# An attention stage with six instead of seven SBUF slots for transposed probabilities

## The chip, the cores and the metric

The program runs on one core of a Trainium2 chip. The metric is device microseconds of that core for one execution, from the first to the last instruction of the program and what the launch adds around it. Time before: 2432.88 us, the median of three runs from 2427.23 to 2445.01.

## The reference

The network has two layers over x of 8 x 512 x 128 (batches, tokens, width). Only the attention of layer 0 is touched. It has 16 heads of width 8, a bias that depends on the head and on the distance of two tokens, a softmax over 512 keys, and the product with the values:

```python
proj = jnp.einsum('bld,ed->ble', x, w_in)
k_, v_, q_ = (proj[..., :d], proj[..., d:2 * d], proj[..., 2 * d:])
bias = tisa_bias(kernel_offsets, kernel_amplitudes, kernel_sharpness, l)
logits = jnp.einsum('bhld,bhmd->bhlm', q, k) * scale + bias[None]
attn = jax.nn.softmax(logits, axis=-1)
out = jnp.einsum('bhlm,bhmd->bhld', attn, v)
```

After it come a mixture of experts (layer 0), a gated delta attention and a second mixture of experts (layer 1), with layer norms and gates between them.

## The kernel before

`network` runs `layer0`, `delta1` and `experts1` one after the other, with a barrier of all engines between stages. Layer 0's attention is `attention0`. Each engine has its own instruction stream there, written out by hand, and the streams are kept together by counting semaphores. An engine works strictly through its own stream: an instruction that waits holds up all that stands behind it.

The work is cut into units. One unit is one head and one tile of 128 rows of queries (or, after the transposition, of keys) by 512. Four heads of a group make a round R of four units; a group has 4 rounds (`LT`), a batch 4 groups, and so a batch takes 16 rounds and the stage 8 x 16 = 128 rounds, with some more at the end. A unit goes through six steps:

1. scores, L696: TensorE multiplies queries and keys of the four heads of round R into the PSUM banks `pS`.
2. score, L477: VectorE adds the bias `Tb`, keeps the extreme of each row in `nmax` and writes the sum to `Pr`. It signals `b_s`.
3. expo, L567: ScalarE takes the exponential in place. It signals `b_exp`.
4. transposes, L710: four rounds later TensorE transposes the unit into one of two PSUM banks `pT`, bank m % 2, and signals `b_pt`. It first waits until unit m-2 has left that bank.
5. evac: the transposed unit is copied from `pT` into slot m % NPS of the SBUF tile `PT`. VectorE copies the even units (L486, signal `b_evd`), ScalarE the odd ones (L574, signal `b_eva`). Before it overwrites the slot, the copy waits on `b_pv` for the product that read it last.
6. values, L724: TensorE multiplies `PT` with the values `vp` into `pO`, and signals `b_pv`.

With m = 4(R-4) for the first unit that is transposed in round R, the streams of one round are:

- TensorE: transposes m and m+1; scores of the four heads of round R, each of which waits for the scoring pass of the same head a round earlier; transposes m+2 and m+3; values of units m-4 to m-1; the misc work of the round.
- VectorE: evac m; two scoring passes; evac m+2; two scoring passes; the misc work.
- ScalarE: in every fourth round first `take` (L580, copy of `pO` to `oT`); evac m+1; two exponentials; evac m+3; two exponentials; the misc work.

The misc work shares the one PSUM bank `pM` and stands at fixed positions p = R % 16: T (turn the tokens for the router) at p = 0, r (router logits and arg max) at 1, o (an output group: reciprocal, gate, residual; L438 to L445) at 2, 6, 10 and 14, t and c (turn the next batch's tokens; ranks) at 3, q (query projection, copied by ScalarE) at 4, 7, 11 and 13, k (key projection, copied by VectorE, L396) at 5, 8, 12 and 15, v at 9. Beside it VectorE has a normalization at p = 2 (L386), moments at p = 7 (L451 to L458) and two small operations at p = 9, and ScalarE a square root with its table load at p = 8 (L560). `take` stands at the head of rounds with p = 1, 5, 9 and 13. `misc("c")` stands on TensorE ahead of the scores of round p = 3, and writes `pM`, so that it waits for the o work of round p = 2.

`NPS` is used at the shape of `PT`, in the two copies and in `values`. `wmod`, the modulation weights of the start, lies in the first three slots before the rounds begin.

Of the kernel before, what the change touches and what calls it, by code (L numbers as in the profile page):

```python
# [106 lines left out]
def attention0(nc, g, a, wr, LG, mx, slot):  # L107
# [10 lines left out]
    with Stage(nc, ["s_par", "s_c", "s_wl", "s_wm", "s_x0", "s_x1", "s_id", "s_silu", "s_cT", "s_cTs", "s_mc",  # L118
# [19 lines left out]
        hT = r.sb("hT", [D, L])  # L138
        Pr = r.sb("Pr", [P, 2 * HG, LT, L])
        nmax = r.sb("nmax", [P, 2 * HG, LT])  # L140
        NPS = 7
        PT = r.sb("PT", [P, NPS, L])
        oT = r.sb("oT", [P, 2, L])
        rec = r.sb("rec", [P, LT, HG])
# [72 lines left out]
        with nc.Block() as block:  # L217
# [92 lines left out]
            def _(dve):  # L310
# [69 lines left out]
                def normed(b):  # L380

                    if b:
                        dve.wait_ge(r["b_mm"], USE[("t", b - 1)] + 1)
                    for t in range(LT):
                        n = b * LT + t
                        last = V.tensor_scalar(xh[:, t, :], xt(n), mv[:, n, 0:1], rstd[:, n:n + 1],  # L386
                                               ALU.subtract, ALU.mult)
                    last.then_inc(r["b_xn"], 1)
# [92 lines left out]
                def evac(m):  # L481

                    dve.wait_ge(r["b_pt"], m + 1)
                    if m >= NPS:
                        dve.wait_ge(r["b_pv"], m - NPS + 1)
                    V.tensor_copy(PT[:, m % NPS, :], pT[m % 2][:, :]).then_inc(r["b_evd"], 1)  # L486
                normed(0)
# [40 lines left out]
            def _(act):  # L528
# [41 lines left out]
                def evac(m):  # L570
                    act.wait_ge(r["b_pt"], m + 1)
                    if m >= NPS:
                        act.wait_ge(r["b_pv"], m - NPS + 1)
                    A_(PT[:, m % NPS, :], pT[m % 2][:, :], ACT.Copy).then_inc(r["b_eva"], 1)  # L574
# [370 lines left out]
def layer0(nc, g, a, later):  # L945

    sb = lambda n, sh, d=F32: later.enter_context(nc.sbuf_tensor(n, sh, d))
    pr = sb("pr", [P, CK * CK // 4])
    xo = sb("xo", [P, D])
    LG = pr[:, 0:NT * E0].rearrange("p (n e) -> p n e", e=E0)  # L950
    mx = xo[:, 0:NT]
    wr = sb("wr", [D, E0])
    slot = sb("slot", [P, NT], I32)
    with nc.sbuf_tensor("MODB0", [P, B, 3, D], F32) as rows0:
        g["MODB"] = rows0
        attention0(nc, g, a, wr, LG, mx, slot)
    w = dict(pr=pr, xo=xo, Wqk=sb("Wqk", [D, 2 * KD]), Wcv=sb("Wcv", [D, KS, VD]), Wz=sb("Wz", [D, VD]),
             Wo=sb("Wo", [P, VD // P, D]), cw=sb("cwq", [P, 8, KS]), hT=sb("hTa", [D, B, KS - 1 + L]),
             bT=sb("bT", [P, NCK, 2 * HV]), gT=sb("gT", [P, NCK, 2 * HV]), GC=sb("GC", [P, 2, NCK, 4, 4, 2]),
             sel=sb("sel", [P, P]), eps=sb("eps", [P, 2]), d32=sb("d32", [P, CK]), dtb=sb("dtb", [P, 1]),  # L960
             nA=sb("nA", [P, 1]), S=sb("S", [P, 4, 4, 2 * DK]), O=sb("O", [P, 2, 2, 512]), zs=sb("zs", [P, 2, 2, 512]))
    experts0(nc, g, a, LG, mx, slot, w)
    return w
# [1723 lines left out]
```

## Time and profile before

| | |
|---|---|
| time, median of 3 runs | 2432.88 us |
| time of the profiled execution | 2445.01 us |
| its span, first to last instruction | 2443.2 us |
| TensorE matmul busy | 2033.1 us (83%) |
| VectorE busy | 1815.0 us (74%) |
| ScalarE busy | 1465.4 us (60%) |
| GpSimd busy | 784.3 us (32%) |
| mean granted TensorE clock | 0.904 of full speed |

The profiled execution is the slowest of the three runs, 12.1 us above their median, and 1.8 us of it lie outside the span. Busy shares are means over stages of different kind; the matmuls are pipelined, so that a busy TensorE is not one at its peak. In the timeline each line is a start time, a duration, the engine, the line of the kernel, the operation with what it writes and reads, and the count of instructions merged into it; in brackets the idle time before it and what ended that. An engine may start its next instruction while the last one is still writing, so that a copy of 0.69 us is followed by the next instruction 0.60 us after its start.

### The profile page before, as it was taken

How to read it: one execution, taken by the hardware profiler on the slowest of the kernel's cores; microseconds unless marked ns; L12 is line 12 of the kernel's file. 1: busy time of each engine (PE TensorE's matmuls, PEld its weight loads, DVE VectorE, ACT ScalarE, POOL GpSimd, SP SyncE). 2: the span in 40 equal slices, each digit the busy share in tenths (PEclk: the TensorE clock that was granted, in tenths of full speed). 3: DMA queues.
4: the chain of work that ended last, by engine and by line, in shares of the span. 5: the costliest groups of instructions: out<-in, count | busy, mean ns of one | idle time of the engine just before them, and what ended most of it. 6: DMA issues, size and time to landing. Idle time of an engine off the chain costs nothing. (4 is left out here: it accounts for less than half of the span.)

```text
span 2443.2 us, 64355 instructions
## 1 busy us (share of the span) xinstructions
PE 2033.1 (83%) x25432; PEld 1273.3 (52%) x25432; DVE 1815.0 (74%) x4443; ACT 1465.4 (60%) x4032; POOL 784.3 (32%) x851
## 2 busy tenths in 40 slices
PE   6999999999985744888899989898888874869984
PEld 2545545545444622565556656666565553546552
DVE  5888888888872357988999998889999815663333
ACT  3787877777762243577777777777777571323221
POOL 0000010011003431344444444444444532005884
PEclk7999999999997976899999999999999985889997
DMA  6000000000005311000000000000000004334334
GB/s 242 1 1 10 6 10 5 6 10 5 10 5 141 90 42 30 11 13 13 13 14 14 13 4 19 9 13 14 13 14 4 5 5 125 93 93 104 45 44 91
DMA packets 110364, 85.57 MB, mean 35 GB/s; under 512 B 22430, under 2 KB 97858, under 8 KB 109936
## 3 DMA queue, kind: packets, MB, share of 16 engines
q1 hardware_dynamic: 96496, 68.31, 9.6%
q0 software_dynamic: 13568, 13.14, 3.3%
q8 instruction: 202, 3.31, 0.6%
q14 instruction: 98, 0.80, 0.1%
HBM read 59.22 MB, written 22.71 MB: 34 GB/s over the span
## 5 line engine op out<-in xcount | busy, mean ns | idle before, releaser
L567 ACT ACTIVATE Pr<-Pr,nmax 128x512 f32<-128x512 f32 x512 | 340.5, 714 | 126.6 <-DVE nmax L477 126.4
L477 DVE CUSTOM_DVE_ANT_0 Pr<-bank,Tb 128x512 f32<-128x512 f32 x512 | 331.3, 685 | 73.5 <-PE bank L696 72.8
L710 PEld LDWEIGHTS bank<-ident,Pr 128*128 128x128 f32 x2048 | 230.0, 143 | 183.6 <-DVE PT L486 98.7
L710 PE MATMUL bank<-ident,Pr 128*128 128x128 f32 x2048 | 285.6, 280 | 33.8 <-DVE PT L486 22.6
L2474 PE MATMUL bank<-Wcv,hw 128*128 128x512 f32 x512 | 247.8, 629 | 5.7 <-ACT bank L2265 3.4
L2078 DVE TENSOR_TENSOR pr<-AC,Tc 128x30 f32<-128x30 f32 (+14 forms) x480 | 212.1, 442 | 31.6 <-POOL Tc L1952 17.8
L2079 DVE TENSOR_TENSOR Tc<-Tc,pr 128x30 f32<-128x30 f32 (+14 forms) x480 | 198.2, 413 | 16.5
L486 DVE COPY PT<-bank 128x512 f32<-128x512 f32 x256 | 175.9, 687 | 21.5 <-PE bank L710 19.7
L574 ACT ACTIVATE PT<-bank 128x512 f32<-128x512 f32 x256 | 151.5, 592 | 32.1 <-PE bank L724 25.6
L1901 POOL TENSOR_TENSOR Xs<-vt,Xs 128x512 f32<-128x512 f32 x64 | 80.9, 1278 | 242.6 <-DVE Xs L1994 242.2
L2474 PEld LDWEIGHTS bank<-Wcv,hw 128*128 128x128 f32 x512 | 98.3, 200 | 112.4 <-issue 102.1
L696 PE MATMUL bank<-kp,qp 8*128 8x512 f32 x1024 | 152.1, 661 | 0.0
L266 POOL DMA_INDIRECT disp<-H,slot x32 | 31.8, 993 | 353.4 <-DVE slot L422 296.9
L724 PE MATMUL bank<-PT,vp 128*9 128x512 f32 x1024 | 138.6, 611 | 0.0
L2309 ACT ACTIVATE O<-O,nrm 128x64 f32<-128x64 f32 x512 | 125.3, 336 | 0.3 <-DVE nrm L2006 0.3
L2232 ACT ACTIVATE osq<-O 128x64 f32<-128x64 f32 x512 | 122.7, 248 | 0.0
L1929 POOL TENSOR_TENSOR O<-O,zs 128x512 f32<-128x512 f32 x64 | 84.6, 1326 | 114.2 <-ACT O L2309 114.1
L253 POOL TENSOR_SCALAR H<-X,rs,nm 128x128 f32<-128x128 f32 x32 | 13.9, 448 | 321.4 <-DVE nm L463 321.4
L2040 DVE SCALAR_TENSOR_TENSOR bank<-raw,cwq,bank 128x256 f32<-128x256 f32 x256 | 111.8, 482 | 5.6 <-ACT bank L2265 2.7
L1913 POOL TENSOR_TENSOR S<-S,GC 128x1024 f32<-128x1024 f32 x60 | 114.7, 1911 | 0.0
L1580 POOL DMA_INDIRECT acc<-eo,ids x64 | 100.9, 1577 | 40.7 <-issue 18.6
L2497 PE MATMUL bank<-S,kq 64*32 64x128 f32 x4096 | 111.5, 279 | 2.2 <-DVE S L2094 2.2
(407 smaller groups left out, 4370.3 us busy)
## 6 DMA issues: line engine op xcount, KB each, us to landing
aB<-alpha SPq DMA_DIRECT2D x64, 128.0 KB, 2.8
Tb<-scores SPq DMA_DIRECT2D x4, 1792.0 KB, 13.3
w<-in_L_ffn_W SPq DMA_DIRECT2D x16, 256.0 KB, 5.5
rawW<-in_L_ffn_up_w SPq DMA_DIRECT2D x16, 256.0 KB, 3.1
rawW<-in_L_ffn_gw SPq DMA_DIRECT2D x16, 256.0 KB, 3.6
rawW<-in_L_ffn_down_w SPq DMA_DIRECT2D x16, 256.0 KB, 4.1
disp<-Pr SPq DMA_DIRECT2D x1, 2580.0 KB
xin<-disp SPq DMA_DIRECT2D x8, 322.5 KB, 6.5
```

Source lines behind the costliest of these rows:

```text
L477: V.tensor_tensor_reduce(out=Pr[:, s, i, :], in0=pS[hh][:, :], in1=Tb[:, h, at:at + L], scale=-1.0, scalar=3.0e38, op0=ALU.add, op1=ALU.mi ...
L486: V.tensor_copy(PT[:, m % NPS, :], pT[m % 2][:, :]).then_inc(r["b_evd"], 1)
L567: A_(Pr[:, s, i, :], Pr[:, s, i, :], ACT.Exp, scale=-1.0, bias=nmax[:, s, i:i + 1])\
L574: A_(PT[:, m % NPS, :], pT[m % 2][:, :], ACT.Copy).then_inc(r["b_eva"], 1)
L696: mm(pS[hh][:, :], qp[rows, G % SLOTS, i * P:(i + 1) * P], kp[rows, G % SLOTS, :], start=True, stop=True, tile_position=(32 * hh, 0)).then ...
L710: last = TR(pT[m % 2][:, t * P:(t + 1) * P], Pr[:, (G % 2) * HG + hh, t, j * P:(j + 1) * P], ident[:, :])
L724: mm(pO[32 * hh:32 * hh + HD0 + 1, :], vp[:, b % 2, j, G % NG * HG + hh, :], PT[:, m % NPS, :], start=(j == 0), stop=(j == LT - 1), tile_p ...
L2078: link(V.tensor_tensor(o, bcast(AC[:, i + 1:CK, i], 2, i), bcast(Tc[:, i, 0:i], 1, n), ALU.mult))
L2079: link(V.tensor_tensor(Tc[:, i + 1:CK, 0:i], Tc[:, i + 1:CK, 0:i], o, ALU.add))
L2232: last = A_(osq[:, of], O[:, k % 2, f, of], ACT.Square, accum_out=nrm[:, k % 2, at:at + 1])
L2309: last = A_(of, of, ACT.Copy, scale=nrm[:, k % 2, HF * f + h:HF * f + h + 1])
L2474: last = mm(o[:, :], tokens(k, i), Wcv[:, i, 512 * f:512 * f + 512], start=(i == 0), stop=(i == KS - 1))
```

## The change

`PT` has six slots instead of seven. The slot of unit m is m % 6, and the copy of unit m waits for the product of unit m-6 where it waited for that of unit m-7. No instruction is added or removed; all SBUF tiles that are allocated behind `PT` in this stage move down by one slot, 2048 bytes in each partition.

```diff
@@ -138,7 +138,7 @@
         hT = r.sb("hT", [D, L])
         Pr = r.sb("Pr", [P, 2 * HG, LT, L])
         nmax = r.sb("nmax", [P, 2 * HG, LT])
-        NPS = 7
+        NPS = 6
         PT = r.sb("PT", [P, NPS, L])
         oT = r.sb("oT", [P, 2, L])
         rec = r.sb("rec", [P, LT, HG])
```

## Rows read from the trace of the kernel before

**Rows 1.** Busy by stretch: PE, PEld, DVE, ACT, POOL, clock, DMA share, GB/s.

```profile
75.60:733.30 657.70, 616.91 (x4445) 327.17 (x4447) 556.04 (x1592) 507.52 (x836) 53.55 (x72) 0.98 0.02 6
391.80:399.20 7.40, 6.04 (x46) 3.50 (x47) 6.50 (x23) 4.31 (x8) 0.00 (x0) 0.82 0.01 2
```

**Rows 2.** Waits from 75.6 to 733.3 us: waiter, releaser, total, times, longest.

```profile
ACT Pr L567 <- DVE nmax L477: 118.9, 111, 2.9
...
DVE Pr L477 <- PE bank L696: 57.4, 82, 1.2
```

**Rows 3.** Timeline of TensorE: the products of p = 0, sixteen rounds apart.

```profile
297.14 1.05 PE L724 MATMUL bank<-PT,vp 128*9 128x512 f32 x8
...
381.11 1.04 PE L724 MATMUL bank<-PT,vp 128*9 128x512 f32 x8
```

**Rows 4.** Timeline of one round, p = 14, and the start of the next.

```profile
455.14 0.69 DVE L477 CUSTOM_DVE_ANT_0 Pr<-bank,Tb 128x512 f32<-128x512 f32 x1 [0.80 <-PE bank L696]
...
455.87 1.33 ACT L567 ACTIVATE Pr<-Pr,nmax 128x512 f32<-128x512 f32 x2 [0.88 <-DVE nmax L477]
...
456.07 1.04 PE L724 MATMUL bank<-PT,vp 128*9 128x512 f32 x8
...
456.37 0.69 DVE L486 COPY PT<-bank 128x512 f32<-128x512 f32 x1
456.97 0.68 DVE L477 CUSTOM_DVE_ANT_0 Pr<-bank,Tb 128x512 f32<-128x512 f32 x1
...
457.05 0.66 PE L684 MATMUL bank<-ident,oT 128*128 128x128 f32 x4
457.20 0.60 ACT L574 ACTIVATE PT<-bank 128x512 f32<-128x512 f32 x1
...
458.18 0.25 DVE L438 RECIPROCAL rec<-bank 128x16 f32<-128x16 f32 x1
...
458.51 1.14 PE L696 MATMUL bank<-kp,qp 8*128 8x512 f32 x8
...
459.45 0.69 DVE L486 COPY PT<-bank 128x512 f32<-128x512 f32 x1
...
460.20 1.09 PE L710 MATMUL bank<-ident,Pr 128*128 128x128 f32 x8 [0.55 <-DVE PT L486]
...
461.22 0.62 PE L724 MATMUL bank<-PT,vp 128*9 128x512 f32 x4
```

**Rows 5.** Timeline of p = 8: ScalarE's square root, its copies, TensorE behind them.

```profile
427.59 1.28 ACT L560 ACT_TABLE_LOAD   x1
...
429.00 0.58 ACT L580 ACTIVATE oT<-bank 128x512 f32<-128x512 f32 x1
...
429.48 0.59 ACT L574 ACTIVATE PT<-bank 128x512 f32<-128x512 f32 x1
...
430.12 0.66 PE L710 MATMUL bank<-ident,Pr 128*128 128x128 f32 x4 [0.85 <-ACT PT L574]
...
430.70 0.62 PE L724 MATMUL bank<-PT,vp 128*9 128x512 f32 x4
```

**Rows 6.** Timeline of p = 1 and p = 2: router, normalization, the scores behind.

```profile
388.24 0.19 DVE L406 COPY pr<-bank 128x32 f32<-128x32 f32 x1 [0.40 <-PE bank L669]
...
390.02 0.69 DVE L486 COPY PT<-bank 128x512 f32<-128x512 f32 x1
...
393.67 1.11 DVE L386 TENSOR_SCALAR xh<-X,mv,rstd 128x128 f32<-128x128 f32 x4
...
395.88 1.47 PE L696 MATMUL bank<-kp,qp 8*128 8x512 f32 x8
```

**Rows 7.** Timeline of VectorE at p = 7: the moments and the next copy.

```profile
421.41 0.86 DVE L451 BATCH_NORM_STATS2 st<-X 128x6 f32<-128x128 f32 x4
...
422.80 0.69 DVE L486 COPY PT<-bank 128x512 f32<-128x512 f32 x1
```

**Rows 8.** Instructions on tile PT: count, ns at least, median, at most, first and last start.

```profile
L486 DVE COPY PT<-bank x256: 678/686/693, 66.7 to 732.1; 128x512 f32<-128x512 f32 x128
```

## The prediction

> **What bounds the kernel now.** I read the busy times by stretch first, then the waits inside the attention stage, then its timeline instruction by instruction. Only the stretch from 75.6 to 733.3 us holds the instruction that changes its wait [rows 1]; stages behind it start after a barrier and have the same instructions, so whatever the stage gains or loses passes on to the end unchanged. In that stretch TensorE is busy 616.9 of 657.7 us, 94%, VectorE 556.0 us, 85%, ScalarE 507.5 us, 77% [rows 1]. So TensorE sets the pace of most rounds, and both other engines wait for it or for each other: ScalarE 118.9 us for scoring passes, VectorE 57.4 us for scores [rows 2]. The regularity is striking: sixteen rounds from 297.14 to 381.11 take 83.97 us [rows 3], 5.25 us each.
>
> **What the change does in a round.** Write m for the first unit transposed in round R. At its start the products up to m-5 have been issued; those of m-4 to m-1 come in the round itself, after the transposes of m+3. Now count what each of the four copies waits for. With seven slots: m-7, m-6, m-5 are older, and only unit m+3, on ScalarE, waits for a product of its own round (m-4). With six slots m and m+1 need m-6 and m-5, still older, but m+2 needs m-4 and m+3 needs m-3. So the copy of m+2 on VectorE gets a wait that it did not have, on the same block of four products for which ScalarE's copy waits already.
>
> When does that wait end? The block of products starts at 456.07 and lasts 1.04 us; ScalarE's copy, which needs its first product alone, starts at 457.20, 1.13 us after the block's start [rows 4]. So the four heads' products finish together, and m-3 costs ScalarE nothing more than m-4. VectorE's copy started at 456.37 and would now start at 457.20: 0.83 us later [rows 4]. Behind it in VectorE's stream are two scoring passes, the misc work and the next copy of m+4; ScalarE's two exponentials wait for those passes; TensorE's next transposes (m+4) wait for the bank that the late copy empties, its next scores for the passes.
>
> **The length of a round after the change.** The round now restarts at each block of products. I follow the chains from the start of one block (0) to the start of the next, all with durations of [rows 4] unless said. The copy of m+2 starts at 1.13, the passes at 1.73 and 2.34 (0.60 apart), misc work on VectorE at 2.95 (456.37 to 458.18 is 1.81).
>
> - VectorE's tail: misc work D, then the copy of m+4; TensorE starts the transposes 0.75 after the copy's start (459.45 to 460.20), the block 1.02 later (461.22). Round = 2.95 + D + 1.77 = 4.72 + D.
> - ScalarE's tail: an exponential starts 0.73 after its scoring pass (455.14, 455.87), so the last one at 3.07, its successor 0.61 later. Then its misc work A, the copy of m+5, 0.64 to the transposes of m+5, 0.58 to the block [rows 5]. Round = 3.68 + A + 1.22 = 4.90 + A.
> - The scores of the fourth head wait for the last pass, whose result is there at about 3.05; some 1.1 for the scores and 1.02 for the transposes: 5.2. This is a floor.
> - TensorE alone: less than the 5.25 of today in nearly all positions. It is the bound no more.
>
> D and A by position: the o work takes 1.27 (458.18 to 459.45), a copy of 512 columns 0.60 on VectorE [rows 4] and 0.48 on ScalarE (429.00 to 429.48) [rows 5]; the router work 1.78 (388.24 to 390.02) [rows 6]; the moments 1.39 [rows 7]; square root, its table load and `take` 1.89 (427.59 to 429.48) [rows 5]. At p = 2 the ranks stand ahead of the scores and wait for normalization and o work: 393.67 to 395.88, 2.21 after the misc work began [rows 6], so scores start at 5.16, and the block at 5.16 + 1.1 + 1.02 = 7.28.
>
> Sixteen rounds: k alone (p = 5, 15) 5.33 each; q, or k and `take` (11, 12, 13) 4.90 + 0.48 = 5.38; o (6, 10, 14) 5.99; two ScalarE copies (0, 4) 4.90 + 0.96 = 5.86; t (3) and v with two small operations (9) I estimate at 5.6; moments (7) 6.11; router (1) 6.50; square root (8) about 6.9 with 0.1 of idle in it; p = 2 7.28. Together 10.66 + 16.14 + 17.97 + 11.72 + 11.2 + 6.11 + 6.50 + 6.9 + 7.28 = 94.48 us against 83.97, 10.5 us more. The wait stands in 127 rounds, 7.94 times sixteen: **+83 us**. The first and the last batch lack some misc work; their rounds are shorter before and after by about as much.
>
> **The clock.** TensorE's granted clock is 0.98 over the stretch, and fell for a moment where it had waited longest: 0.82 over the 7.40 us from 391.80 [rows 1], which stretch held an idle time of TensorE ahead of the ranks and scores; 7.40 x 0.18 makes 1.3 us lost. After the change TensorE idles between 0.3 and 2.7 us in every round, most at p = 1, 2 and 8. If the clock falls once more in each of the eight batches, that is 8 x 1.3 = 10 us. I take that value; none is the lower bound, three times per batch the upper, 31 us.
>
> **The sum.** 83 + 10 = 93 us. On the profiled execution's own 2445.0 us that makes 2538; that execution is 12 us above the median of the runs, and for a median I put 2433 + 93 = 2526 us.
>
> On the same rows one can weigh a rule of the Trainium skill. TensorE has only 0.3 us of idle time per round now, 6% of 5.25. Perfetto Trace Analysis, Optimization Strategy, says that the same gap coming again and again on the engine that should be saturated can mean too few buffers in SBUF or PSUM. By it the change should make such a gap, which is what the chains above give too, and it speaks against the change.
>
> **Rivals.**
>
> 1. *The wait is hidden; same time.* VectorE has 15% of idle time, 0.8 us a round [rows 1], just the size of the delay, and TensorE at 94% would be the bound as before. For it: the idle time before 455.14 is 0.80 us [rows 4]. Against it: that idle time stands ahead of the scoring passes, before the block of products, and the delay comes behind it; nothing in the second half of the round takes it up. Price 0: 2433 us. Perfetto Trace Analysis, Identifying Performance Opportunities, says that improving a kernel generally means improving its most-contended engine; read the other way, what is done to a less busy one would not matter, and that would be this rival.
> 2. *An early release.* If the first product's signal came after its own 0.6 us and not at the block's end, the copy would start at about 0.7 and each round be 0.4 shorter: 83 - 127 x 0.4 = 32 us, 2465. Against it: ScalarE's start at 457.20 [rows 4].
> 3. *The delay is paid in full in every round.* 127 x 0.83 = 105 us, and with the clock at its upper bound 136: 2538 to 2569. Against it: by the chains sixteen rounds grow by 10.5 us and not by 16 x 0.83 = 13.3, since in k and q rounds TensorE's own work hides a part.
> 4. *Faster.* Tiles behind `PT` lie elsewhere, and an engine might reach them faster. For faster by 1%, 24 us, each of 768 VectorE passes in the stage would have to save 0.03 us. The copies spread over 0.678 to 0.693 us only [rows 8]: even all at the minimum they save 256 x 0.008 = 2 us. I see no other gain: a slot less releases nothing earlier.
>
> **How the numbers follow.** Forecast 0.78, full price 0.09, early release 0.06, hidden 0.05, faster 0.02. The forecast's own range goes from no clock loss and a few us less in the chains (2433 + 70) to the upper clock bound and a few more (2433 + 120); with the lower part of the full price the range is 2498 to 2558. One per cent is 24 us, about what a measurement of this kernel can tell from no change; the early release, at 32, is above it. So faster 0.02, same 0.05, slower 0.93.
>
> **What would show it.** In the changed profile VectorE's copies L486 should wait about once a round for the product L724, some 127 times, half a microsecond to one each, and start within 0.1 us of ScalarE's L574. The products' blocks should lie 5.3 to 5.4 us apart in q and k rounds, 6.0 in o rounds, 7.2 at p = 2. TensorE's busy share in the stage should fall from 94% to about 82 to 85%, the stage last some 740 to 755 us, and all behind it stay within a few us. The prediction is wrong if the copy of m+2 starts earlier than the block's end, if the rounds stay at 5.0 to 5.2, or if the clock falls in a large part of the stage.

## The result and the profile after

The changed kernel takes 2535.88 us (median of 5 runs) against 2430.28 us of the kernel before in the same comparison: ratio 1.0436, 95% interval 1.0408 to 1.0465, slower by 105.6 us. Predicted were 2526 us (2498 to 2558) and 93 us more. One of the five runs was in a slow state, 5729.33 us at a granted clock of 1.0; the ratio leaves it out, and the median of the other four is 2535.72 us. The profiled execution of the changed kernel took 2550.71 us, with a span of 2548.9 us against 2443.2; like that of the kernel before it lies above the median of its runs, here by 15 us.

First where the time went. Busy times by stretch of the changed kernel (columns as in [rows 1]), the attention stage from the first product to the end of the last rounds, and all behind it:

```profile
75.80:838.40 762.60, 670.92 (x4442) 348.24 (x4443) 556.03 (x1588) 517.82 (x836) 53.57 (x72) 0.95 0.02 6
838.40:2548.90 1710.50, 1353.58 (x20838) 920.08 (x20832) 1224.12 (x2699) 928.89 (x3155) 726.38 (x759) 0.89 0.16 39
```

The stage grew from 657.7 [rows 1] to 762.6 us, by 104.9; what lies behind it took 2443.2 - 733.3 = 1709.9 us before and 1710.5 now. VectorE is busy for as long as before, 556.0 us: no work was added, only waiting. The granted clock of the stage fell from 0.98 to 0.95.

The waits from 75.8 to 838.4 us (waiter, releaser, total, times, longest):

```profile
DVE PT L486 <- PE bank L724: 173.8, 126, 4.0
ACT Pr L567 <- DVE nmax L477: 171.6, 192, 3.1
...
ACT PT L574 <- PE bank L724: 65.5, 116, 4.8
PE bank L710 <- DVE PT L486: 62.2, 107, 1.8
...
DVE Pr L477 <- PE bank L696: 22.3, 46, 1.9
```

The kernel before has these rows for the third and the fourth, and none for the first:

```profile
ACT PT L574 <- PE bank L724: 22.9, 51, 3.2
PE bank L710 <- DVE PT L486: 22.6, 39, 1.6
```

The first row is new: VectorE's copy waits for the products 126 times. The second and the last answer to [rows 2]: ScalarE waits for the scoring passes 171.6 us instead of 118.9, and VectorE waits for scores 22.3 us instead of 57.4, since its idle time has moved from there to the copy. The fourth is TensorE itself, held by the bank that VectorE empties late, 62.2 us instead of 22.6.

One round in the timeline, p = 14 as in [rows 4]:

```profile
416.49 1.04 PE L724 MATMUL bank<-PT,vp 128*9 128x512 f32 x8
...
417.63 0.69 DVE L486 COPY PT<-bank 128x512 f32<-128x512 f32 x1 [1.17 <-PE bank L724]
417.66 0.60 ACT L574 ACTIVATE PT<-bank 128x512 f32<-128x512 f32 x1 [0.44 <-PE bank L724]
418.24 0.68 DVE L477 CUSTOM_DVE_ANT_0 Pr<-bank,Tb 128x512 f32<-128x512 f32 x1
...
418.37 1.09 PE L710 MATMUL bank<-ident,Pr 128*128 128x128 f32 x8 [0.25 <-DVE PT L486]
...
419.39 1.32 PE L696 MATMUL bank<-kp,qp 8*128 8x512 f32 x8
...
419.45 0.25 DVE L438 RECIPROCAL rec<-bank 128x16 f32<-128x16 f32 x1
...
420.72 0.69 DVE L486 COPY PT<-bank 128x512 f32<-128x512 f32 x1
...
421.46 1.09 PE L710 MATMUL bank<-ident,Pr 128*128 128x128 f32 x8 [0.75 <-DVE PT L486]
...
422.49 1.05 PE L724 MATMUL bank<-PT,vp 128*9 128x512 f32 x8
```

The copy starts 1.14 us after the products, together with ScalarE's (forecast 1.13); the passes end and the o work begins at 2.96 (2.95); the copy of m+4 starts at 4.23; the next products come at 6.00 us (5.99). Before, this round took 5.15.

Fourteen rounds, from the products of p = 0 to those of p = 14 (timeline of TensorE):

```profile
427.87 1.04 PE L724 MATMUL bank<-PT,vp 128*9 128x512 f32 x8
...
511.44 1.04 PE L724 MATMUL bank<-PT,vp 128*9 128x512 f32 x8
```

That is 83.57 us. The forecast's sixteen rounds of 94.48 us without the last two (5.99 and 5.33) make 83.16. So in this stretch the chains were right to half a per cent, and most of what is missing lies elsewhere. It shows at p = 2 in another batch (timeline of TensorE, then the busy times of the stretch behind it):

```profile
348.17 0.19 PE L676 MATMUL bank<-ohb,tri 128*128 128x32 bf16 x1 [1.75 <-DVE o L441]
...
349.83 1.97 PE L710 MATMUL bank<-ident,Pr 128*128 128x128 f32 x8
351.73 1.90 PE L724 MATMUL bank<-PT,vp 128*9 128x512 f32 x8
353.56 1.12 PE L648 MATMUL bank<-ident,xh 128*128 128x128 f32 x4
```

```profile
348.20:355.10 6.90, 6.90 (x36) 3.42 (x37) 3.88 (x12) 1.96 (x4) 0.00 (x0) 0.56 0.00 0
```

TensorE had waited 1.75 us for the o work. Its granted clock over the next 6.9 us was 0.56, nearly all of it at the lower level of 1.2 GHz, and transposes that take 1.09 us took 1.97. The products of this batch are at 342.37 and 351.73, 9.36 us apart, where my chain gave 7.28. One batch on, the same round has the full clock and takes 7.26 us (busy times of both rounds, the clock third from the end):

```profile
342.37:351.73 9.36, 7.61 (x42) 3.99 (x41) 6.36 (x22) 4.36 (x8) 0.00 (x0) 0.68 0.00 0
440.27:447.53 7.26, 5.04 (x42) 2.75 (x41) 5.75 (x19) 3.52 (x7) 0.00 (x0) 1.00 0.01 2
```

In that batch too TensorE had waited for the o work, 1.97 us, and still the clock stayed up. So the length of this one wait does not decide whether the clock falls; what does is open.

The same can be done for all rounds. Between the first and the last block of products lie 126 intervals. Before, 9 of them have a granted clock below 1.00, in 6 separate falls; in the changed kernel 26, in 12 falls. Put for each of these the length that the same place has at full clock, in another batch or in another run below with the same waits: the 126 intervals would then take some 651 us before and 737 after. By this estimate the chains make 86 us of the growth and the lower clock the other 19, 25 us now against 6 before.

### The profile page after: what moved, and what is told of

Same layout as the page of the kernel before. It is cut to its first block and busy times, and to the rows that moved or that the text cites. A ratio compares the mean times of both kernels' runs of the same rounds, so it can differ in the third digit from the quotient of the medians.

```text
span 2548.9 us, 64356 instructions
## 1 busy us (share of the span) xinstructions
PE 2078.4 (82%) x25432; PEld 1291.6 (51%) x25432; DVE 1824.3 (72%) x4443; ACT 1476.3 (58%) x4032; POOL 784.9 (31%) x851
## 5 line engine op out<-in xcount | busy, mean ns | idle before, releaser
L710 PE MATMUL bank<-ident,Pr 128*128 128x128 f32 x2048 | 301.4, 289 | 82.4 <-DVE PT L486 62.2
L2078 DVE TENSOR_TENSOR pr<-AC,Tc 128x30 f32<-128x30 f32 (+14 forms) x480 | 206.8, 431 | 33.4 <-POOL Tc L1952 19.6
L2079 DVE TENSOR_TENSOR Tc<-Tc,pr 128x30 f32<-128x30 f32 (+14 forms) x480 | 205.3, 428 | 16.5
L696 PE MATMUL bank<-kp,qp 8*128 8x512 f32 x1024 | 170.2, 666 | 0.0
L724 PE MATMUL bank<-PT,vp 128*9 128x512 f32 x1024 | 147.8, 649 | 0.0
```

The lines of the kernel that those rows point to most:

```text
L696: mm(pS[hh][:, :], qp[rows, G % SLOTS, i * P:(i + 1) * P], kp[rows, G % SLOTS, :], start=True, stop=True, tile_position=(32 * hh, 0)).then ...
L710: last = TR(pT[m % 2][:, t * P:(t + 1) * P], Pr[:, (G % 2) * HG + hh, t, j * P:(j + 1) * P], ident[:, :])
L724: mm(pO[32 * hh:32 * hh + HD0 + 1, :], vp[:, b % 2, j, G % NG * HG + hh, :], PT[:, m % NPS, :], start=(j == 0), stop=(j == LT - 1), tile_p ...
L2078: link(V.tensor_tensor(o, bcast(AC[:, i + 1:CK, i], 2, i), bcast(Tc[:, i, 0:i], 1, n), ALU.mult))
L2079: link(V.tensor_tensor(Tc[:, i + 1:CK, 0:i], Tc[:, i + 1:CK, 0:i], o, ALU.add))
```

## The experiments

Each run below is compared with the kernel before on the same chip. Beside the ratio I give the length of the stage in the profiled execution, 657.7 us before and 762.6 after the change. The stage tells the kernels apart more sharply than the total: with the same code behind it, the rest of the span was 1786 us in the profile of the changed kernel and 1771 in that of the next run. Each stage is read from one execution.

**Is it the wait or the place of the tiles?** The tile keeps seven slots, six are used:

```diff
-        PT = r.sb("PT", [P, NPS, L])
+        PT = r.sb("PT", [P, NPS + 1, L])
```

> The tile keeps its seven slots, so that every tile behind it lies where it lay before, but only six of them are used in turn; the waits are those of the changed kernel. If the later wait makes the loss: as the changed kernel, 2536 us (2528 to 2545), ratio to before 1.043. If the place of the tiles behind made it: 2430 us, ratio 1.00.

Ratio 1.0486 (1.0452 to 1.0520), 2551.54 us; stage:

```profile
75.80:838.10 762.30, 670.23 (x4424) 345.23 (x4422) 553.90 (x1584) 516.40 (x833) 54.63 (x74) 0.95 0.02 6
```

The stage is as long as in the changed kernel to 0.3 us, and 27 of the 126 intervals are below full clock, as 26 were there. The place of the tiles has no part in it; the wait makes the loss. The median lies above the range of either theory, and not by the stage; the profile is of the fastest of the five runs, 2534.87 us, so that where the others lost their time isn't shown.

**Which copy's wait?** Three slots for VectorE's units and four for ScalarE's (on the kernel before):

```diff
-        NPS = 7
-        PT = r.sb("PT", [P, NPS, L])
+        NE, NO = 3, 4
+        PT = r.sb("PT", [P, NE + NO, L])
+        slot_of = lambda m: NE + m // 2 % NO if m % 2 else m // 2 % NE
+        back = lambda m: 2 * NO if m % 2 else 2 * NE
...
-                    if m >= NPS:
-                        dve.wait_ge(r["b_pv"], m - NPS + 1)
-                    V.tensor_copy(PT[:, m % NPS, :], pT[m % 2][:, :]).then_inc(r["b_evd"], 1)
+                    if m >= back(m):
+                        dve.wait_ge(r["b_pv"], m - back(m) + 1)
+                    V.tensor_copy(PT[:, slot_of(m), :], pT[m % 2][:, :]).then_inc(r["b_evd"], 1)
```

ScalarE's copy is edited in the same way, and the product in `values` reads slot `slot_of(m)`; those lines are left out here.

> Seven slots as before, but three for VectorE's even units and four for ScalarE's odd ones: VectorE's copy of m+2 has to wait for the product m-4 of its own round as in the changed kernel, ScalarE's copy of m+3 for m-5 and so for none of its own round. If VectorE's wait makes the whole loss: 2536 us (2525 to 2545), since ScalarE's exponentials behind the free copy still wait for the late scoring passes. If two copies starting together, or ScalarE's wait, made a part of it: clearly below, 2430 to 2500.

Ratio 1.0452 (1.0405 to 1.0500), 2547.96 us, a little above the range; stage 765.6 us at a clock of 0.95. The waits of this run, whose line numbers are two higher:

```profile
ACT Pr L569 <- DVE nmax L479: 244.4, 190, 2.9
DVE PT L488 <- PE bank L726: 178.6, 126, 4.0
```

ScalarE's copy no longer waits for the products, and the time is the same: ScalarE now waits 244.4 us for scoring passes instead of 171.6 + 65.5 us for passes and products. VectorE's wait alone is enough for the whole loss. It costs as much with seven slots, if they are shared out in this way.

**Is it the blocked stream or the bank held longer?** The changed kernel, with the copy of m+2 behind the third scoring pass:

```diff
-                    if 0 <= m < NR * HG:
-                        evac(m + 2)
                     if R < NR:
                         score(R * HG + 2)
+                    if 0 <= m < NR * HG:
+                        evac(m + 2)
+                    if R < NR:
                         score(R * HG + 3)
```

> Six slots, and VectorE's copy of m+2 stands behind the third scoring pass of the round instead of ahead of it. The copy starts no earlier than in the changed kernel (1.13 us after the products' start), but only one scoring pass is left behind it. If the loss is that the waiting copy blocks VectorE's stream: the third pass runs in the idle time, VectorE's tail falls to 4.11 us + misc and ScalarE's to 4.29 us + misc, TensorE bounds many rounds at 5.0 us again, the sum of sixteen rounds is 86.3 against 84.0 us of before: 2454 us (2438 to 2470). If it is the PSUM bank that the late copy holds from TensorE: no gain, about 2536 us.

Ratio 1.0122 (1.0091 to 1.0152), 2466.34 us; stage:

```profile
75.80:765.90 690.10, 631.65 (x4437) 324.42 (x4433) 563.12 (x1588) 518.58 (x836) 53.63 (x72) 0.97 0.02 6
```

The copy comes no earlier, 1.13 us after the products (timeline of this run, whose line numbers are one higher behind the edit):

```profile
421.40 1.05 PE L725 MATMUL bank<-PT,vp 128*9 128x512 f32 x8
...
422.53 0.69 DVE L486 COPY PT<-bank 128x512 f32<-128x512 f32 x1
```

Yet 72.5 of the 104.9 us are gone. So it is mostly the waiting copy that holds up the scoring passes behind it. What stays is 32 us in the stage and 30 in the total; I had expected 24.

**What does the clock cost?** The changed kernel with idle products for TensorE, whose results are overwritten unread:

```diff
                     if ranked_at(R) >= 0:
+                        pe.wait_ge(r["b_s"], min(R - 1, NR - 1) * HG + 1)
+                        for _ in range(2):
+                            mm(pS[0][:, :], wv[:, :], hT[:, :], start=True, stop=True)
                         misc("c", ranked_at(R))
                     if R < NR:
                         scores(R)
+                    if batch_at(R, ROUTE_AT + 1) in range(B):
+                        pe.wait_ge(r["b_pm"], USE[("r", batch_at(R, ROUTE_AT + 1))] + 1)
+                        mm(pM[:, :], wv[:, :], hT[:, :], start=True, stop=True)
```

> The changed kernel with idle work for TensorE, whose result nobody reads: one product of 128x128 by 128x512 behind the scores of rounds p = 2 and two ahead of the ranks of rounds p = 3, where TensorE idles 1.5 and 2.1 us. If the clock falls there because TensorE idles, and this is what the sum left out: the rounds to p = 3 go from 9.2 back to 7.1 us where they were disturbed, 8 to 12 us in all: 2525 us (2518 to 2530), ratio 1.039. If the chains alone make the loss: 2536 us or a little more.

Ratio 1.0399 (1.0360 to 1.0439), 2534.46 us; stage:

```profile
75.80:823.40 747.60, 671.22 (x4478) 346.15 (x4477) 556.36 (x1590) 517.32 (x836) 53.62 (x72) 0.98 0.02 6
```

More work for TensorE, and the stage is 15.0 us shorter, with the clock back at 0.98; 12 of the 126 intervals are below full clock instead of 26. In the total the difference to the changed kernel isn't resolved, 2534.46 against 2535.88 us with overlapping intervals, and the total misses its range (2518 to 2530). The gain rests on the stage of one execution each; the two stages with the same waits above agreed to 0.3 us.

**One idle time or all of them?** The changed kernel, the ranks' product behind the scores:

```diff
-                    if ranked_at(R) >= 0:
-                        misc("c", ranked_at(R))
                     if R < NR:
                         scores(R)
+                    if ranked_at(R) >= 0:
+                        misc("c", ranked_at(R))
```

> The changed kernel, with the product of the ranks behind the scores of p = 3 instead of ahead of them. By the chains the round to p = 3 falls from 7.1 to 7.0 us, which is nothing; but TensorE does its scores earlier and the one idle time of 2.1 us ahead of the ranks is split. If the clock's fall at p = 3 comes from that idle time: the disturbed rounds of 9.2 us vanish, about 10 us less than the changed kernel in the stage, 2526 us. If it comes from the idle time of p = 1 to p = 3 as a whole: no gain.

Ratio 1.0408 (1.0357 to 1.0460), 2528.99 us; stage 755.2 us, clock 0.96: 7.4 us less, between the two theories. In these single profiles splitting the idle time helps, and filling it helps about twice as much.

The same move in the kernel before:

> The kernel before, with the same move of the ranks. Chain: the round to p = 3 falls from 6.18 to 5.93 us; with the disturbed ones back to it 4 to 9 us less: 2430 us, ratio 0.997. If the gain of 13 us that the same move brought with the products ahead of the transposes is the move's alone, it comes here too: ratio 0.995.

Ratio 0.9984 (0.9962 to 1.0006), 2428.60 us; stage 654.8 us, 2.9 less. In the stage that is below the 4 to 9 us expected, and in the total the 5.6 us aren't resolved. The 13 us of the second theory did not come; the move brought them only together with another place of the products (the last two experiments below).

**Can six slots do without the wait?** TensorE issues the products ahead of the second pair of transposes, with six slots, seven and five:

```diff
-                    if 0 <= m < NR * HG:
-                        transposes(m + 2)
-                        transposes(m + 3)
                     if 0 <= R - LT - 1 < NR:
                         values(R - LT - 1)
+                    if 0 <= m < NR * HG:
+                        transposes(m + 2)
+                        transposes(m + 3)
```

> Six slots, and TensorE issues the four products of a round behind its scores and ahead of the transposes of m+2 and m+3, not behind them. Counted from the scores' start: products at 1.07 us, transposes 2.05, so the copy of m+2 can start at 2.7 when the products have long been done; before it started at 2.4, in the changed kernel at 3.2. If the loss is the wait for products that stand behind the transposes, it is gone with six slots; and as the next transposes follow 1 us later behind the copies, the tails on VectorE and ScalarE are hidden too, o rounds fall to about 4.6 us, sixteen rounds to about 80.5 against 84.0 us before: 2405 us (2390 to 2425). If six slots are too few in themselves: 2500 us and more.

> The same order of TensorE with seven slots. If only the place of the products counts, equal to the kernel with six slots within 5 us: 2405 us. If a seventh slot is worth something by itself: faster than with six by 10 us or more.

> The same order of TensorE with five slots. Now ScalarE's copy of m+1 has to wait for the product m-4 of its own round: start 2.2 us behind the scores' start instead of before it. Its exponentials and the copy of m+3 shift behind it, and the transposes of m+5 start at 4.6 us, the next scores at 5.1. If a copy's wait for a product of its own round is what costs, but only by what the stream behind it lacks in slack: rounds of 5.1 us and more, sixteen about 84 us, 2435 us (2420 to 2455), 30 us above the kernel with six slots. If waits behind the products cost nothing any more in this order: 2405 us.

Six slots: ratio 1.0022 (0.9995 to 1.0048), 2441.0 us. Seven: 0.9997 (0.9972 to 1.0023), 2438.46 us. Five: 1.0135 (1.0087 to 1.0183), 2468.17 us. The stages:

```profile
75.80:735.30 659.50, 618.95 (x4457) 337.28 (x4449) 558.40 (x1595) 511.25 (x837) 53.67 (x72) 0.97 0.02 6
```

```profile
75.80:735.30 659.50, 614.73 (x4419) 335.43 (x4419) 556.15 (x1597) 509.14 (x834) 57.23 (x76) 0.97 0.02 7
```

```profile
75.80:773.90 698.10, 634.94 (x4427) 331.61 (x4419) 561.32 (x1597) 493.63 (x835) 57.13 (x76) 0.97 0.02 6
```

Six and seven slots are equal to the 0.1 us of the row, and both equal the kernel before to 2 us; I had expected 2405 us for either. With five, a copy waits for products of its own round again, now ScalarE's:

```profile
ACT PT L574 <- PE bank L724: 197.5, 126, 4.9
```

and 38.6 us are back in the stage and 27.2 in the total (expected 30 more than with six). The gain over the kernel before that I expected, 25 us, did not come. One reason shows in a timeline of the kernel with six slots, at the o round of p = 14 and behind it:

```profile
456.71 1.14 PE L696 MATMUL bank<-kp,qp 8*128 8x512 f32 x8
...
461.22 1.31 PE L696 MATMUL bank<-kp,qp 8*128 8x512 f32 x8
...
463.44 1.09 PE L710 MATMUL bank<-ident,Pr 128*128 128x128 f32 x8
...
463.87 1.33 ACT L567 ACTIVATE Pr<-Pr,nmax 128x512 f32<-128x512 f32 x2 [1.27 <-DVE nmax L477]
...
465.17 0.43 PEld L710 LDWEIGHTS bank<-ident,Pr 128*128 128x128 f32 x4 [0.60 <-ACT Pr L567]
...
466.39 1.14 PE L696 MATMUL bank<-kp,qp 8*128 8x512 f32 x8
```

The o round itself is as short as expected: scores at 456.71 and 461.22, 4.51 us apart. But the round behind it is the first of a group, whose transposes need the exponentials of the round before; those are on time no more, and the next scores come at 466.39, 5.17 us later. Over the stage TensorE's weight loads for the transposes waited for exponentials 26 times, 16.8 us, against 13 times and 11.6 us in the kernel before. So a chain that had slack had become the bound here, and my sum left it out. That it explains all of the 25 us isn't shown.

**The fastest.** Products ahead of the transposes, six slots, and the ranks' product behind both:

```diff
-                    if ranked_at(R) >= 0:
-                        misc("c", ranked_at(R))
                     if R < NR:
                         scores(R)
                     if 0 <= R - LT - 1 < NR:
                         values(R - LT - 1)
+                    if ranked_at(R) >= 0:
+                        misc("c", ranked_at(R))
```

> As the kernel with six slots and the products ahead of the transposes, and the product of the ranks at p = 3 behind scores and products instead of ahead of the scores, so that TensorE doesn't wait there for VectorE's o work. If that wait of 1.5 to 2 us per batch is on the path and lets the clock fall: 10 us less, 2395 us (2380 to 2410). If it is covered: the same.

Ratio 0.9951 (0.9929 to 0.9974), 2424.48 us, 16.5 us less than without the move (expected 10 less, from a start that was too low, 2405); stage, 12.5 us less:

```profile
75.80:722.80 647.00, 607.93 (x4435) 331.64 (x4435) 555.53 (x1590) 509.48 (x835) 55.66 (x74) 0.99 0.02 7
```

Clock 0.99. It beats the kernel before by half a per cent with a slot less, a small gain, though its interval lies below 1. On top of it, VectorE's o work ahead of its normalization at p = 2:

> The fastest kernel so far (six slots, products ahead of the transposes, ranks behind the products), and VectorE does the o work of p = 2 ahead of the normalization instead of behind it, so that the bank of the misc work is free 1.0 us earlier. If that bank still holds TensorE at p = 3: 0.5 to 1 us per batch, 4 to 8 us less, 2419 us. If VectorE's own stream is what is late there: nothing, 2424 us.

Ratio 0.9951 (0.9921 to 0.9981), 2424.99 us; stage 647.3 us. Nothing more: freeing the bank earlier does not help, which fits VectorE's own stream being late there but does not show it.

## Why the prediction came out as it did

- *What each copy waits for.* Right: 126 new waits of VectorE on the products, and with the rings VectorE's wait alone gives the whole loss. Their length was misjudged: half a microsecond to one each was forecast, and 173.8 us in 126 waits are 1.38 each. VectorE's waits for scores (57.4 us before, 22.3 now) have moved into them, a shift that the forecast did not count and that does not change the sum.
- *When the wait ends.* Right: 1.14 us after the products' start, against 1.13; the four products finish together. The early release is out.
- *The length of the rounds.* Right: o rounds 6.00 against 5.99, fourteen rounds 83.57 against 83.16 us. The copy that stands later in its stream shows that the blocked scoring passes were most of the mechanism. Over all rounds the chains make 86 us by the estimate above, against 83 in the sum.
- *The clock.* This is the term that was mis-sized: 8 more falls of 1.3 us, 10 us, where the estimate above gives 19. There were 6 more falls, not 8, but each costs more: 12 falls cost 25 us now, and 6 cost 6 us before. In the changed kernel a fall at p = 2 made its round 9.36 us instead of 7.26, 2.1 more, and the next one 6.55 instead of 5.69. Filling two of the idle times gave 15.0 us back. My upper bound of 31 us held the loss, and so the total stayed in the range; its ends, 2498 and 2558, lie 5 us outside the 2503 and 2553 of my bounds, which I gave no reason for and which did not matter. Why the clock falls in one batch and not in another, after the same waits, stays open.
- *The stage* should have lasted 740 to 755 us and lasted 762.6, mostly for the same reason. TensorE's busy share should have fallen to 82 to 85% and is 88% (670.9 of 762.6): busy time grew by 54 us with the same work. The lower clock accounts for about 25 of them: summed over the intervals, one minus the granted clock times the length is 10 us before and 36 now. The scores' rows grew by 18 us (139.9 to 157.9), and did so at a clock of 0.98 too (156.8 with the idle products). The rest I can't assign.
- *The rivals.* Hidden: out, though VectorE had 15% idle time; it stood ahead of the scoring passes, not behind the copy. Full price: near in the total, 105, but by another sum: the round of p = 14 grew by 0.85 us, but a k round at full clock only from 5.00 to 5.32. That 86 and 19 add up to the rival's number is chance. Place of the tiles: 0.3 us.
- *The rule on bubbles* in the Trainium skill, Perfetto Trace Analysis, Optimization Strategy, that a gap repeated on the engine that should be saturated can mean too few buffers: the trace agrees in so far as TensorE's waits for VectorE's copy are now 62.2 us in 107 places, against 22.6 in 39. But a seventh slot is not the only cure: with the products issued earlier, six slots take 659.5 us in the stage, as seven do.

## What to carry to other kernels

In this kernel the number of slots of a ring mattered at the point where a writer had to wait for a reader of its own round. With the products early, seven slots were worth no more than six; one slot below the point cost 38.6 us in the stage. What the wait costs depends on what is queued behind it. Count for each writer which reader it needs and where that reader stands in its engine's stream; moving the reader forward may be cheaper than a slot. And VectorE's 15% of idle time did not hide the delay, since it stood ahead of the delay in VectorE's stream and not behind it.

## What the runs showed of the hardware that I had not expected

More work made the stage faster: three idle products per batch on TensorE, and the stage fell from 762.6 to 747.6 us while the clock rose from 0.95 to 0.98. The falls of the clock do not follow from one wait: at p = 2 TensorE kept the full clock after a wait of 1.97 us in one batch and ran at 0.56 after one of 1.75 us in another, where it had already been at 0.62 from 341.4 to 344.8 us. And busy shares mislead: the changed kernel's TensorE is busy 670.9 us in the stage, 54 more than before, for the same instructions, and the lower clock makes only about half of that.
